# Attention scores on 32 array rows a head, with the causal mask added inside VectorE's reduction

**Trace summary.** The page is one execution under the profiler, slowest core; times in us unless marked ns, Lnnn a source line. Parts: engine busy times, 40 slices in busy tenths (PEclk is TensorE's granted clock), DMA queues, the critical chain, the costliest instruction groups (busy, mean ns, idle before and its releaser), DMA issues.

```text
span 1242.7 us, 25307 instructions
## 1 busy us (share of the span) xinstructions
PE 1045.0 (84%) x6717; PEld 739.9 (60%) x6718; DVE 740.6 (60%) x1659; ACT 770.0 (62%) x1787; POOL 507.3 (41%) x922
## 2 busy tenths in 40 slices
PE   4648889999999999999997899999925683799990
PEld 3524445555555555555543788888823463799990
DVE  7757567666676776666763544434458891455545
ACT  3425767788787877887875455555536450566653
POOL 2038773333323323332324033333331477366663
PEclk9879999999999999999998999999976797899995
DMA  9941110000000000000012311111161111455526
GB/s 200 174 61 43 36 39 4 2 0 0 0 0 0 0 0 0 0 0 0 1 34 103 99 48 44 43 47 43 32 190 36 54 52 52 125 141 140 141 75 203
DMA packets 77048, 70.18 MB, mean 56 GB/s; under 512 B 8428, under 2 KB 63480, under 8 KB 76982
## 3 DMA queue, kind: packets, MB, share of 16 engines
q1 hardware_dynamic: 67462, 52.09, 17.8%
q0 software_dynamic: 8864, 16.94, 4.1%
q10 hardware_dynamic: 656, 0.34, 0.1%
HBM read 40.40 MB, written 30.31 MB: 57 GB/s over the span
## 4 chain that ended last, share of the span: by engine, by line
PE 66%; POOL 11%; ACT 6%; DMA 5%; issue 5%; DVE 4%; SPq 2%; ACTq 0%; POOLq 0%
PE psum L1473 11%; PE psum L1454 10%; PE psum L1414 10%; POOL sorted_rows L1596 8%; PE psum L1358 6%; PE psum L1315 5%; PE psum L1230 3%; PE psum L1437 3%; DMA bias_rows<-bias_p 3%; PE psum L1232 3%; PE psum L1231 3%; ACT pT L1139 2%; PE psum L1304 2%; ACT kz L1107 2%; PE psum L1417 2%
## 5 line engine op out<-in xcount | busy, mean ns | idle before, releaser
L810 DVE TENSOR_REDUCE mpart<-psum 128x4 f32<-128x512 f32 x576 | 364.0, 686 | 181.7 <-PE psum L1417 104.2
L1139 ACT ACTIVATE pT<-psum 128x512 f32<-128x512 f32 (+3 forms) x768 | 338.5, 500 | 132.4 <-PE psum L1473 125.2
L1473 PE MATMUL psum<-qm,kz 128*128 128x512 f32 (+2 forms) x768 | 289.5, 406 | 9.6 <-ACT pT L1139 8.6
L1680 POOL TENSOR_SCALAR_AFFINE_SELECT pT<-pT 128x128 f32<-128x128 f32 x512 | 150.3, 304 | 338.8 <-ACT pT L1139 333.3
L1414 PE MATMUL psum<-kz,qs 128*128 128x512 f32 x576 | 236.3, 425 | 20.0 <-ACT qs L1110 17.3
L1473 PEld LDWEIGHTS psum<-qm,kz 128*128 128x128 f32 x768 | 140.4, 191 | 75.9 <-ACT pT L1139 58.2
L1454 PE MATMUL psum<-pT,Vs 128*32 128x512 f32 (+3 forms) x1536 | 164.5, 500 | 16.6 <-POOL pT L1680 16.5
L1414 PEld LDWEIGHTS psum<-kz,qs 128*128 128x128 f32 x576 | 107.8, 189 | 116.7 <-DVE mpart L810 80.3
L1596 POOL DMA_INDIRECT sorted_rows<-rows,slot_i x128 | 126.2, 986 | 81.8 <-issue 36.2
L1618 POOL DMA_INDIRECT expert_rows<-yo,destf x71 | 68.9, 970 | 159.4 <-ACT yo L1012 154.2
L1628 POOL DMA_INDIRECT expert_rows<-pyo,destf x78 | 92.8, 1189 | 62.3 <-DVE pyo L734 47.7
(11 more groups left out here) (218 smaller groups left out, 1774.1 us busy)
## 6 DMA issues: line engine op xcount, KB each, us to landing
praw<-in_w SPq DMA_DIRECT2D x39, 256.0 KB
yback<-expert_rows SPq DMA_DIRECT2D x16, 512.0 KB, 7.4
sorted_rows<-pad_rows SPq DMA_DIRECT2D x1, 5070.0 KB, 59.2
px<-sorted_rows SPq DMA_DIRECT2D x39, 130.0 KB, 3.1
sorted_rows<-pad_rows SPq DMA_DIRECT2D x1, 4615.0 KB, 29.9
xg<-sorted_rows SPq DMA_DIRECT2D x71, 65.0 KB, 1.8
wst<-in_W SPq DMA_DIRECT2D x4, 1024.0 KB, 6.6
xres<-in_x SPq DMA_DIRECT2D x4, 512.0 KB, 8.5
```

Source lines behind the costliest of these rows:

```text
L810: nc.vector.reduce_max(mpart[:, :, i, jt], psum[:, bank, :].rearrange("p (j k) -> p j k", j=HPG), AX).then_inc(sem("ring_vec"), 1)
L1139: nc.scalar.activation(pT[:, (g % 4) * HPG + j, 0:width], psum[:, bank, skip:skip + width], ACT.Exp, scale=HD ** -0.5).then_inc(sem("exp_d ...
L1473: nc.tensor.matmul(psum[:, 4 + (NB * n + u) % SCORES, 0:width + skip], kz[n % 2][:, j, jt * P:(jt + 1) * P], qm[n % 2][:, q0 - skip:q0 + w ...
L1680: nc.gpsimd.affine_select(out=blk, in_=blk, compare_op=ALU.is_ge, fill=0.0, base=0, pattern=[[1, P]], channel_multiplier=-1).then_inc(sem( ...
```

**Timings so far.**

| | before |
|---|---|
| median of three runs | 1239.27 us |
| profiled execution: its own time, its span | 1244.88 us, 1242.7 us |
| TensorE busy, share of the span | 1045.0 us, 84% |
| ScalarE busy | 770.0 us, 62% |
| VectorE busy | 740.6 us, 60% |
| GpSimd busy | 507.3 us, 41% |
| maxima of the A units, VectorE (L810) | 576 instructions, 364.0 us |
| exponentials, ScalarE (L1139) | 768 instructions, 338.5 us |
| copies of the keys into `kz`, ScalarE (L1107) | 128 instructions, 77.6 us |
| mean granted TensorE clock | 0.938 of full speed |

**Task.**

```python
q = split_heads(lora_linear(xn, wq, aq, bq))      # (4, 16, 1024, 8)
k = split_heads(lora_linear(xn, wk, ak, bk))
v = split_heads(lora_linear(xn, wv, av, bv))
scores = einsum('bhqd,bhkd->bhqk', q, k) / sqrt(8)
scores = where(tril(ones((1024, 1024))), scores, -inf)
ctx = einsum('bhqk,bhkd->bhqd', softmax(scores), v)
x = x + lora_linear(ctx, wo, ao, bo) + moe(xn)
```

**Modification.** A units become one head and one query tile each, with all its keys (128 to 1024) in a slot of two banks, two slots in all; the product contracts over the head's 32 rows alone, and B products do the same. The mask product is gone: `tensor_tensor_reduce` adds a mask tile `causal`, writes the sum to `masked` and reduces to the maximum. `kz` is replaced by `kT`, one copy of the key stack. Key and query stacks are transposed and copied in one unit of eight tiles instead of two of four. Units have other places in the order, and the last A units of an iteration's queries run within the iteration that uses them. The load of the first mixture's weights uses another buffer order and waits.

```diff
-        kz = [at(f"kz{i}", Z + 16384 * i, [HPG, SEQ], F32R) for i in range(2)]
+        kT = [at(f"kT{i}", Z + 16384 * i, [SEQ], F32R) for i in range(2)]
+        masked = [at(f"masked{i}", Z + 20480 + 4096 * i, [SEQ]) for i in range(2)]
+        causal = at("causal", Z + 159744, [SEQ])
...
-        RING, SCORES, OUT = 4, 3, 7
...
+        def a_columns(i):
+
+            keys = (i + 1) * P
+            if keys <= CHUNK:
+                return 0, [(0, max(keys, 256), 0)]
+            first = keys - max(keys - CHUNK, 256)
+            return CHUNK - first, [(0, first, CHUNK - first), (first, keys - first, CHUNK)]
+
+        A_FIRST, A_SPAN = 9, 46
+
+        def a_places():
+
+            cost = [150 + (i + 1) * P for i in range(TPB)]
+            total, before, placed = HPG * sum(cost), 0, []
+            for i in range(TPB):
+                heads = list(range(HPG))
+                while heads:
+                    u = A_FIRST + A_SPAN * before // total
+                    j = min(heads, key=lambda j: ((u + 2 - j) % HPG not in (0, 3), (u + 2 - j) % HPG))
+                    heads.remove(j)
+                    placed.append((u, ("A", i, j)))
+                    before += cost[i]
+            return placed
+
+        A_UNITS = a_places()
+
         def ring_units(n):
 
-            nxt, nxt2 = n + 1 < NIT, n + 2 < NIT
-            a = [("A", i, jt) for i in range(TPB) for jt in range(i + 1)]
-
-            cost_b = [b_columns(u // HPG)[1] + 64 for u in range(A_END)]
-            units, given = [], 0
-            for u in range(NB):
-                while nxt and given < len(a) and (given + 1) * sum(cost_b) <= len(a) * sum(cost_b[:u + 1]):
-                    units.append((u, a[given]))
-                    given += 1
-                if u == 6 and nxt:
-                    units.append((u, ("k", 1)))
-                if u == 7 and n >= 1:
-                    units.append((u, ("o", 1)))
-                if u == 27 and n >= 0:
-                    units.append((u, ("o", 0)))
-                if u == 34 and nxt2:
-                    units.append((u, ("k", 0)))
-                if u in (36, 38) and nxt2:
-                    units.append((u, ("q", (u - 36) // 2)))
-                if u in (41, 44) and nxt:
-                    units.append((u, ("m", int(u == 44))))
-            return units
+            units = []
+            if n >= 0:
+                units += [(u - NB, w) for u, w in A_UNITS if u >= NB]
+                units += [(11, ("m", 1)), (27, ("o", 0))]
+            if n >= 0 and n + 1 < NIT:
+                units.append((2, ("k", 0)))
+            if n >= 1:
+                units.append((7, ("o", 1)))
+            if n + 1 < NIT:
+                units += [(u, w) for u, w in A_UNITS if u < NB]
+                units.append((32, ("m", 0)))
+            if n + 2 < NIT:
+                units.append((38, ("q", 0)))
+            return sorted(units, key=lambda x: x[0])
 
         by_vector = ("A", "o")
 
-        FRONT = [(0, ("k", 0)), (0, ("q", 0)), (0, ("q", 1))]
+        FRONT = [(0, ("k", 0)), (0, ("q", 0))]
         BACK = [(0, ("o", 1))]
 
         def ring_before(n):
...
+                        wait(v, "ring_vec", cn.vec - 2, PER_VEC, turn)
                     wait(v, "ring_full", idx, PER_ALL, turn)
+                    if turn is not None and w[0] == "A":
+                        v.sem_inc(sem("vec_waited"), 1)
                     if w[0] == "A":
-                        _, i, jt = w
-                        nc.vector.reduce_max(mpart[:, :, i, jt], psum[:, bank, :].rearrange("p (j k) -> p j k", j=HPG),
-                                             AX).then_inc(sem("ring_vec"), 1)
+                        _, i, j = w
+                        keys = (i + 1) * P
+                        nc.vector.tensor_tensor_reduce(
+                            masked[PLACE[w] % 2][:, 0:keys], slot(index, a_columns(i)[0], keys), causal[:, SEQ - keys:SEQ],
+                            1.0, -BIG, ALU.add, ALU.max, mall[:, j, i:i + 1]).then_inc(sem("ring_vec"), 1)
+                        if w == LAST[0]:
+                            maxima(n + 1, 0, cn, turn)
+                        if w == LAST[1]:
+                            maxima(n, 1, cn, turn)
                     else:
-                        output_unit(v, n - w[1], turn, w[1], bank)
+                        output_unit(v, n - w[1], turn, w[1], index)
                         if n == NIT - 1:
                             (weights_hi_lo if w[1] == 1 else weights_hi)()
-                if n + 1 < NIT:
-
-                    par = (n + 1) % 2
-                    wait(v, "ring_vec", cn.vec, PER_VEC, turn)
-                    step_a(v, nc.vector.tensor_reduce(mall[:], mpart[:], AX, ALU.max), n, turn, 1)
-                    step_a(v, nc.vector.tensor_scalar(negm[:], mall[:], -1.0, None, ALU.mult), n, turn, 2)
-                    step_a(v, nc.vector.tensor_copy(negh[:], negm[:]), n, turn, 3)
-                    cols = tq[par][:].rearrange("p (t j) r -> p j t r", j=HPG)
-                    nc.vector.tensor_copy(cols[:, :, :, 24], negh[:].bitcast(F32))
-                    nc.vector.tensor_tensor(cols[:, :, :, 25], negm[:], negh[:].bitcast(F32),
-                                            ALU.subtract).then_inc(sem("m_ready"), 1)
+
+            PLACE = {w: k for k, (_, w) in enumerate(A_UNITS)}
+            LAST = [[w for _, w in A_UNITS if w[1] == i][-1] for i in (TPB // 2 - 1, TPB - 1)]
+
+            def maxima(m, half, cn, turn):
+
...
-
-                wait(a, "ring_full", idx, PER_ALL, turn)
+            def stack_unit(n, turn, w, index):
+
+                wait(a, "ring_full", index + 1, PER_ALL, turn)
                 kind, half = w[0], w[1]
                 r = slice(half * CHUNK, (half + 1) * CHUNK)
                 if kind == "k":
-                    m = n + 2 if half == 0 else n + 1
-
-                    if m >= 2:
-                        wait(a, "b_full", NB * (m - 2) + (32 if half == 0 else NB), NB, turn)
-                    for j in range(HPG):
-                        last = nc.scalar.activation(kz[m % 2][:, j, r], psum[:, bank, :], ACT.Copy,
-                                                    scale=cst[:, C_HEAD + j:C_HEAD + j + 1])
-                elif kind == "q":
-                    last = nc.scalar.copy(qs[n % 2][:, r], psum[:, bank, :])
-                else:
+
                     if n >= 1:
                         wait(a, "b_full", NB * n, NB, turn)
-                    last = nc.scalar.copy(qm[(n + 1) % 2][:, r], psum[:, bank, :])
+                    last = nc.scalar.copy(kT[(n + 1) % 2][:], slot(index, 0, SEQ))
+                elif kind == "q":
+                    last = nc.scalar.copy(qs[n % 2][:], slot(index, 0, SEQ))
+                else:
+                    m = n + 1 - half
+                    if m >= 2:
+                        wait(a, "b_full", NB * (m - 1), NB, turn)
+                    last = nc.scalar.copy(qm[m % 2][:, r], slot(index, 0, CHUNK))
                 last.then_inc(sem("ring_sca"), 1)
 
             a.wait_ge(sem("stacks_zeroed"), 1)
             build_hi(0, None)
             a.wait_ge(sem("bz_in"), 16)
             for k, (_, w) in enumerate(FRONT):
-                stack_unit(-2, None, w, k % RING, k + 1)
...
                         if n >= 0:
-                            wait(a, "ring_full", all_upto(n - 1, ("m", 1)), PER_ALL, turn)
+                            wait(a, "ring_full", all_upto(n, ("m", 1)), PER_ALL, turn)
                         build_hi(n + 2, turn)
...
 
             def ring_fill(n, turn, w, cn):
 
-                bank = cn.all % RING
-                if len(cn.hist) >= RING:
-                    vec, count = cn.hist[-RING]
+                index = cn.all
+                if len(cn.hist) >= SLOTS:
+                    vec, count = cn.hist[-SLOTS]
                     if vec:
                         wait(pe, "ring_vec", count, PER_VEC, turn)
                     else:
                         wait(pe, "ring_sca", count, PER_SCA, turn)
                 cn.add(w)
                 if w[0] == "A":
-                    _, i, jt = w
-                    m = n + 1
-
-                    if (i, jt) == (0, 0):
-                        count = upto(m - 2, ("q", 1)) if m - 2 >= -1 else len(FRONT)
-                        wait(pe, "ring_sca", count, PER_SCA, turn)
-                    if (i, jt) == (TPB // 2, TPB // 2):
-                        wait(pe, "ring_sca", upto(n, ("k", 1)), PER_SCA, turn)
-                    last = nc.tensor.matmul(psum[:, bank, :], qs[m % 2][:, i * P:(i + 1) * P],
-                                            kz[m % 2][:, :, jt * P:(jt + 1) * P], start=True, stop=(i != jt))
-                    if i == jt:
-                        last = nc.tensor.matmul(psum[:, bank, :], ident_b[:],
-                                                mask_b[:].unsqueeze(1).to_broadcast([P, HPG, P]),
-                                                start=False, stop=True)
```

(117 more changed lines are left out.)

**Forecast.** The prediction let TensorE's order set the end: 27 us a pass even if serial, VectorE 31 us with ring waits. A pass of 31.5 to 32 us, 3 us less, times 16 took 48 us off 1239: 1190 us, range 1158 to 1233.

**Outcome.** Slower: a run takes 19.2% more time than it did.

The changed kernel takes 1477.9 us (median of four runs, 1469.4 to 1484.7) against 1239.3 us: 1.192 times the time before, 95% interval 1.185 to 1.199. The forecast was 1190 us. The profiled execution took 1480.3 us with a span of 1478.5 us.

What follows compares the result with a forecast made beforehand.

Steps and rivals of the forecast that it cites:

- TensorE's order sets the end: Attention loop: TensorE, busy 98.77 us of 100, sets by its order when a pass of 35.0 us ends.
- Four units held for ScalarE cost perhaps 1 us each, so a pass takes 31 us: Two-slot ring in attention: VectorE cannot alternate while ScalarE holds a slot; four units at 1 us raise 27 to 31 us.
- The rival, a pass of 37 us and 1270 us in all: Attention: TensorE waits for VectorE at two slots, or the fused instruction costs twice; slower by over 0.2% had 0.13.
- the whole slower side: Whole kernel: slower than before by over 0.2%, chance 0.13.
- The clock: TensorE in attention: the sum held no term for its clock and used product prices from the old profile.
- Products in disjoint rows overlap and save several us a pass: TensorE's score and exponential-input products: partial overlap on different 32-row groups would shrink their 18 us a pass by several.
- The mask products, 1.9 us a pass: TensorE in attention: eight 512-column mask products a pass go, at 0.24 us each, saving 1.9 us.
- ScalarE saves over 4 us a pass: ScalarE in attention: eight masked key copies, 5.5 us, give way to one of at most two 604 ns copies.
- VectorE stays near 25 us a pass for the maxima: VectorE in attention: 18,432 score elements at 686 ns for 512 stay near 25 us, 27 with outputs and maxima.

**Why the prediction was wrong.**

The main cause of the outcome is the ring between TensorE and the engines that empty its score banks, cut from four slots to two. With four one-bank slots put back and the products still on 32 rows the kernel took 1330.2 us instead of 1477.9, so 148 of the 239 us went. That run also cut score units of over 512 keys in two, but the slots alone have the same effect: halving the ring of the kernel before, and nothing else, took it from 1241.8 to 1365.0 us. The second cause is that the products on 32 rows lower TensorE's granted clock: it was 1.00 in attention before, and 0.50 to 0.69 after, taken over 100 us each. With the kernel before and only its exponential inputs computed on 32 rows, TensorE never paused between 300 and 600 us, and still the clock was 0.91, 0.88 and 0.75 in the three stretches of 100 us; that kernel took 1572.6 us (median; 1512.1 in the execution that was profiled). The two causes work together: of the 148 us some 80 are waits at the same clock (an estimate from a pass of 50.0 us at 0.69 with two slots and one of 45.0 us at 0.65 with four), and the rest goes with the clock, which rose from 0.66 to 0.77 between 300 and 500 us.

Point by point:

- *TensorE's order sets the end.* Right, and it held the answer: TensorE takes its products in order, so one that waits for a slot also holds back, behind it, the products that feed the exponentials. In the changed kernel, from 300 to 500 us, TensorE's weight loads waited 36.0 us for VectorE while VectorE waited 69.8 us for TensorE.
- *Four units held for ScalarE cost perhaps 1 us each, so a pass takes 31 us.* This is the step that failed. It charged the smaller ring only for ScalarE's four units and took VectorE and TensorE to run side by side otherwise. With two slots every unit couples them: in one pass of 51.9 us TensorE's weight loads waited 9.6 us for VectorE, with four slots and a like clock 2.8 us, and for the slots that ScalarE holds under 1 us in all. The halved ring alone made a pass 43.0 us instead of 35.6, and over the whole kernel 123 us.
- *The rival, a pass of 37 us and 1270 us in all.* It named the right mechanism, TensorE waiting for VectorE in order, and the whole slower side had a chance of 0.13. Its size was far too small: in the kernel before with its ring halved a pass took 43.0 us at a clock of 1.00, and the rival had no term for the clock. Its other half, a fused instruction at twice the price, did not happen: 690 ns for 512 elements against 686.
- *The clock.* The sum took every price at 1.00 without saying so: the second term that it put at nothing. With four slots and 32 rows, passes of the same instructions took 35.5 us at 1.00 and 45.0 us at 0.65. In a pass of 51.9 us of the changed kernel, TensorE was idle 5.6 us more than before the change, but busy 10.7 us more. Waits alone did not lower the clock: with the halved ring alone TensorE stood idle 16 us of 200, at most 1 us at a time, and the clock stayed at 1.00. Narrow products alone did, in the kernel of 1572.6 us above. In the two kernels with the new order and all products on 128 rows the clock fell too, but there each stretch at half clock from 300 to 480 us begins in or right behind pauses of TensorE while ScalarE copies keys (one of 3.7 to 3.8 us, or two of 1.6 to 1.7 us in the four-slot form).
- *Products in disjoint rows overlap and save several us a pass.* The overlap is there: an A and a B product of 512 columns started at the same 401.68 us. It gave back nothing on the whole: even at full clock and with four slots a pass took 35.5 us. A likely reason, not tried alone, is that V products and transposes still use all 128 rows between them, and at a change of width the overlap is lost: with the exponential inputs alone on 32 rows, starts were 0.42 to 0.43 us apart instead of 0.24.
- *The mask products, 1.9 us a pass.* They are gone, and no run shows the gain: it lies on an engine that now waits longer than that.
- *ScalarE saves over 4 us a pass.* Its busy time fell from 770.0 to 719.0 us, 3.2 us a pass. Its exponentials waited 340.6 us, so this was worth nothing.
- *VectorE stays near 25 us a pass for the maxima.* Near right: 378.1 us of fused instructions over 16 passes are 23.6 us, and 32 accumulator reads of 83 ns add 2.7 us. The new order and the fused instruction are no large cause, as the four-slot form keeps both (in pieces of at most 512 keys) and had passes of 35.5 us.

Left open: whether the clock answers to the number of rows or to the changes of width, why more slots raised it in the narrow form, and the exact split of the remaining 89 us (1330.2 less 1241.4) between clock and changes of width. The kernels on 128 rows with the new order cannot settle it, because their extra key copies on ScalarE stop TensorE for 3.3 to 3.8 us a pass.

**What to carry to other kernels.**

Count how deep a ring is in units of its slowest reader, not in bytes: the same four banks as two large slots made a producer that works in order and its reader take turns, and on a chain where the producer was 99% busy, putting four slots back gave 148 us. Before products are made narrower in rows, look at what stands between them: narrow ones overlap among themselves, but each change between 32 and 128 rows costs about 0.18 us at a 512-column product (0.42 less 0.24). And put the granted clock into the sum as a term: here narrow products between wide ones brought TensorE down to 1.2 GHz instead of 2.4 for 17 us on end (a clock of 0.50) though it never paused, and with the clock at 0.65 over a pass the same instructions took 45.0 us instead of 35.5.

**What the runs showed of the hardware.**

- At a change between 32 and 128 rows, in both directions, the weight load is not hidden. Between products on 128 rows the load, about 190 ns long, is (starts 0.24 us apart); at a change it is not (0.42 to 0.43 us). The Trainium skill, "TensorE: Matmul & The Clock Gate", section "The mechanism", says that a weight load is pulled ahead of running products when its row group does not conflict or when it goes to the background weights. The trace agrees for 32-row products in different groups, two of which start together at 401.68 us. At a change of width the two products share rows, so by that rule only the background weights could have hidden the load; no run here shows whether they were used.
- TensorE can count as busy all the time and be granted half its clock: 199.99 us busy of 200 at 0.53, when 128-row and 32-row products alternated. It can also be idle 16 us of 200, in pieces of at most 1 us, at a clock of 1.00, when all score products were on 128 rows. The same page, section "What's actually happening", says that the clock gate goes by how busy the engine has been. The trace shows that the profile's busy time does not tell it.
- In the changed kernel the instruction queue moved 20 packets between 300 and 500 us, where the kernel before moved none, and ScalarE had one pause of 2.7 us with nothing else to wait for. TensorE had a pause of 2.3 to 2.4 us at three places of its attention stage (from 403.5, 614.5 and 717.4 us), about 7 us together. The form with four slots on 32 rows moves such packets too, so they are no large part of the 239 us; they were not tried alone.
